# DLRM tower: the last tile's layer 2 sums move to layer 2's own PSUM bank, and their bias product to an earlier place

## The edit

The last tile's layer 2 sums (`h2_at`) are put in columns 256 to 511 of `ps_h2`, the bank whose columns 0 to 255 hold those of the other tiles, instead of in `ps_feat[:, 1]`. The product that adds b2 there, with `start=True`, is issued at the head of `gram_last`, ahead of the transposes of the first of the two half-tile groups, instead of in `layer_1` of the last tile after the dense product. Between it and the last tile's layer 2 now stands layer 2 of tile 2, in the same bank; its first matmul no longer has `start=True`.

```diff
         def h2_at(t):
-            return ps_h2[:, 0:h2n] if t < nt - 1 else ps_feat[:, 1, 0:m2, :].rearrange("p m b -> p (m b)")
+            return ps_h2[:, 0:h2n] if t < nt - 1 else ps_h2[:, h2n:2 * h2n]
...
             def gram_last(t):
 
+                layer_2_bias(t)
                 transpose_group(t, LAST_GROUPS[0])
...
                 if t + 1 < nt:
                     for k in groups[0]:
                         transpose_group(t + 1, k)
-                if t == nt - 1:
-                    layer_2_bias(t)
                 pe.wait_ge(pairs_dve, n_gb * (t + 1))
                 pe.wait_ge(pairs_act, n_gb * (t + 1))
...
                     last = nc.tensor.matmul(h2_at(t), h1_T[:, c, :], w2_sb[:, c, :],
-                                            start=(c == 0 and t < nt - 1), stop=(c == m1 - 1), skip_group_check=True)
+                                            start=(c == 0 and t < nt - 2), stop=(c == m1 - 1), skip_group_check=True)
                 last.then_inc(h2_mm, 1)
```

## The program it belongs to

```python
e = jnp.stack([tbl_0[ids[:, 0]], ..., tbl_25[ids[:, 25]]], axis=1)
combined = jnp.concatenate([dense_features[:, None, :], e], axis=1)
interactions = jnp.einsum('bnd,bmd->bnm', combined, combined)
z = jnp.concatenate([dense_features, interactions[:, _TRIU_I, _TRIU_J]], axis=1)
h = jnp.concatenate([z, dense_features], axis=1)
h = jnp.maximum(h @ W_top1 + b_top1, 0.0)    # 607 x 512
h = jnp.maximum(h @ W_top2 + b_top2, 0.0)    # 512 x 256
y = h @ W_top3                               # 256 x 1
```

## The kernel as it stood

| | us |
|---|---|
| median of three runs | 107.61 |
| lowest, highest | 107.29, 108.05 |
| profiled execution, its own time | 107.58 |
| its span | 105.8 |
| TensorE matmuls busy | 97.3 (92% of the span) |
| TensorE weight loads busy | 83.9 (79%) |
| VectorE busy | 80.9 (77%) |
| ScalarE busy | 58.4 (55%) |
| GpSimd busy | 68.3 (65%) |
| TensorE's share of the chain that ended last | 74% |

### Profiler output for the unedited kernel

The page is one execution under the profiler, slowest core; times in us unless marked ns, Lnnn a source line. Parts: engine busy times, 40 slices in busy tenths (PEclk is TensorE's granted clock), DMA queues, the critical chain, the costliest instruction groups (busy, mean ns, idle before and its releaser), DMA issues.

```text
span 105.8 us, 2656 instructions
## 1 busy us (share of the span) xinstructions
PE 97.3 (92%) x984; PEld 83.9 (79%) x984; DVE 80.9 (77%) x310; ACT 58.4 (55%) x138; POOL 68.3 (65%) x78
## 2 busy tenths in 40 slices
PE   5998789999999999999939999999999985999991
PEld 4846668888888888888929999999999964897980
DVE  4899999999999689995796939979397891386021
ACT  4275999993983991804761359423592315482200
POOL 5778777777877777877777777777777775000000
PEclk9999999999999999999999999999999999999999
DMA  2998937998959992122211222111221222000000
GB/s 44 313 355 220 401 110 248 385 335 334 394 110 380 373 322 88 36 50 56 53 50 50 62 70 57 50 50 50 56 56 50 57 56 59 8 3 0 6 0 1
DMA packets 6190, 14.26 MB, mean 135 GB/s; under 512 B 1825, under 2 KB 2465, under 8 KB 6177
## 3 DMA queue, kind: packets, MB, share of 16 engines
q1 hardware_dynamic: 4128, 9.89, 27.9%
q0 software_dynamic: 2048, 4.20, 13.7%
HBM read 14.08 MB, written 0.00 MB: 133 GB/s over the span
## 4 chain that ended last, share of the span: by engine, by line
PE 74%; DVE 10%; DMA 8%; issue 3%; SPq 1%; POOL 1%; DVEq 0%
PE ps_gram L405 28%; PE ps_h L497 13%; PE ps_gram L439 13%; DMA stage<-in_tables_onehot 6%; PE ps_feat L417 6%; PE ps_h L524 5%; DVE pairs L292 4%; DVE onehot L561 3%; PE ps_h L481 3%; DMA rows<-in_tables_mixed,idx 2%; DVE tbl_lo L618 2%; PE ps_feat L497 2%; PE ps_feat L524 2%; PE ps_feat L424 1%; POOL rows L378 1%
## 5 line engine op out<-in xcount | busy, mean ns | idle before, releaser
L378 POOL DMA_INDIRECT rows<-in_tbl,idx x36 | 37.3, 1037 | 11.0 <-issue 10.7
L378 POOL DMA_INDIRECT rows_direct<-in_tbl,idx x24 | 25.7, 1070 | 7.4 <-issue 7.0
L561 DVE TENSOR_SCALAR onehot<-stage,row_of 128x1024 fp32r<-128x1024 int16 (+1 forms) x44 | 26.3, 662 | 1.0 <-DMA stage<-in_tables_onehot 0.5
L405 PE MATMUL ps_gram<-onehot,tbl_hi 128*128 128x512 f32 x82 | 21.0, 401 | 0.8 <-ACT tbl_hi L698 0.6
L405 PE MATMUL ps_gram<-onehot,tbl_lo 128*128 128x512 f32 x82 | 20.0, 393 | 0.7 <-DVE tbl_lo L618 0.7
L292 DVE COPY pairs<-ps_gram 27x80 f32<-27x80 f32 x64 | 14.9, 232 | 6.5 <-ACT pairs L723 3.6
L497 PE MATMUL ps_h<-pairs,w_sb 128*128 128x128 f32 x140 | 18.1, 277 | 1.7 <-DVE pairs L292 1.7
L405 PEld LDWEIGHTS ps_gram<-onehot,tbl_hi 128*128 128x128 f32 x82 | 15.0, 188 | 5.0 <-ACT tbl_hi L698 1.0
L405 PEld LDWEIGHTS ps_gram<-onehot,tbl_lo 128*128 128x128 f32 x82 | 15.2, 188 | 4.5 <-DVE tbl_lo L618 1.4
L497 PEld LDWEIGHTS ps_h<-pairs,w_sb 128*128 128x128 f32 x140 | 16.6, 192 | 2.3 <-DVE pairs L292 1.9
L439 PEld LDWEIGHTS ps_gram<-feat_T 128*59 128x59 f32 x512 | 14.5, 134 | 1.8 <-issue 1.2
(11 more groups left out here) (53 smaller groups left out, 84.0 us busy)
## 6 DMA issues: line engine op xcount, KB each, us to landing
stage<-in_tables_onehot SPq DMA_DIRECT2D x4, 768.0 KB, 4.7
stage<-in_tables_onehot SPq DMA_DIRECT2D x4, 512.0 KB, 6.0
w_sb<-in_w_sb SPq DMA_DIRECT2D x7, 256.0 KB
stage<-in_tables_onehot SPq DMA_DIRECT2D x1, 640.0 KB, 4.3
rows<-in_tbl,idx POOLq DMA_INDIRECT x36, 2.7
w_sb<-in_W_top SPq DMA_DIRECT2D x1, 512.0 KB
stage<-in_tables_onehot SPq DMA_DIRECT2D x1, 384.0 KB, 3.4
rows_direct<-in_tbl,idx POOLq DMA_INDIRECT x24, 4.7
```

The source lines that it names most:

```text
L378: pool.indirect_dma_start(fetched_rows(t, n), None, table[:, :], bass.IndirectOffsetOnAxis(ap=idx[:, c:c + 1], axis=0),).then_inc(rows_in[ ...
L405: last = nc.tensor.matmul(ps_onehot[:, v % 2, e, :], part_of(v, e + rest)[:, k * P:(k + 1) * P], onehot[:, (CHUNK_AT[v] + c) % n_ring, e, ...
L561: nc.vector.tensor_scalar(onehot_of(v, c), ids_of(v), row_of[:, c:c + 1], None, ALU.is_equal).then_inc(onehot_ready, 1)
```

## On the chip

Change in run time: -0.56%.

| | us |
|---|---|
| before, median of ten (lowest to highest) | 107.83 (107.29 to 108.09) |
| after, median of ten (lowest to highest) | 107.07 (106.58 to 107.91) |
| ratio, with its 95% interval | 0.9944 (0.9918 to 0.9970) |
| profiled execution after, its time and span | 106.76, 104.9 |

By the ratio the kernel after is faster by 0.6% (0.3 to 0.8%), which is 0.6 us of 107.8. The ratio is not the quotient of the two medians, which lie 0.76 us apart. The ratios, and the medians by clock further down, leave out the executions that took over 1.5% longer than the fastest of the same kernel, five in all (109.89 us without the product in the old bank, 108.83 and 109.06 us with three products, 108.77 and 109.91 us with one added to the kernel before), while the single medians of the experiments include them.

What follows compares the result with a forecast made beforehand. TensorE was taken to bound the kernel where the change acts. Taking the bias product off its chain gave 107.61 - 0.6 = 107.0 us, range 106.6 to 107.5 us, with 92% for a change within 1%.

Steps and rivals of the forecast that it cites:

- TensorE alone bounds the end: From the last tile's second gram half at 92.05 us to 103.48 us, the chain of waits stays on TensorE.
- The pair copies would not hold layer 1 up: Copies on VectorE and ScalarE that layer 1 needs end at 95.99 us, 0.36 us before the dense product ends.
- The new bank adds nothing: New bank half adds no wait that shows: last tile's layer 2 starts 4.5 us after VectorE read the other half.
- The size of the gain, 0.6 us: Bias product's 0.62 us between dense product and layer 1 leaves TensorE's chain; nearly all comes back, taken as 0.6 us.
- The product is hidden at its new place, with 0.3 us left: Before the last tile's group 4 transposes, the 0.69 us product fits into TensorE's 0.97 us idle wait for gathered rows.

## Review

### Why the prediction was right, and where it was off

**Main cause.** The forecast was 107.0 us, by taking the bias product off TensorE's chain, and 107.07 us was measured against 107.83 us (ratio 0.9944, 0.9918 to 0.9970). The cause is that product's place: between the dense product and layer 1 it held TensorE, which bounds the end, for 0.82 us. With the product left out and everything else as before, the kernel took 106.90 us against 107.75 us, ratio 0.9918 (0.9875 to 0.9961), and the time from the dense product's end to layer 2's end fell from 7.13 to 6.32 us, as in the kernel after (6.31 us).

**TensorE alone bounds the end: right.** The chain stays on it from the last tile's second gram half through layer 2, and what was taken out there came back whole.

**The pair copies would not hold layer 1 up: right.** They ended at 95.99 us before and at 95.92 us after. After the change layer 1 follows the dense product, which ends at 96.28 us, without a gap.

**The new bank adds nothing: right.** With no product at all the same stretch took 6.32 us with the sums in the old bank and 6.31 us in the new one.

**The size of the gain, 0.6 us: the mis-sized term.** Only the product's own 0.62 us on the chain was counted. It cost 0.82 us there, because the 20 layer 1 matmuls behind it took 2.43 us and take 2.23 us without it. The trace before already showed this: the next 20 took 2.23 us, and the weight load behind the product had 0.33 us of idle time ahead of it. The reason is the product's form: made of 128 rows at the same place, it cost 0.43 us, its weight load started 0.11 us ahead of its matmul, and the kernel took 107.44 us (ratio 0.9956). The other 0.39 us is what a one-row product costs between matmuls of 128 rows. The Trainium skill (TensorEngine Tiling (Array Packing), section "Key Properties") says that a change of tiling mode, not just of tile, drains TensorE. The trace would fit this: around the one-row product the weight loads start with their matmul and not ahead of it, one of them after 0.33 us of idle time. That a one-row product counts as such a change, and that the time is a drain, no run here shows.

**The product is hidden at its new place, with 0.3 us left: right for a TensorE in time, but not in every execution.** In one profiled execution after, the product ended at 87.90 us and the transposes began at 87.99 us, 0.09 us of room: TensorE came to it 0.11 us later than in the trace before, since the gathered rows of the group before had landed later, and the rows for these transposes were there 0.08 us earlier. In another the room was 0.33 us.

The forecast took the 0.97 us of idle time as the same in every execution and as free. It is neither, since it takes up a late TensorE. In a profiled execution of the kernel with the 128-row product at the old place TensorE reached the transposes 1.00 us later than in the trace before, while the gathered rows, which GpSimd fetches at its own pace, came only 0.22 us later: 0.19 us of idle time was left, too little for a product of 0.69 us.

The executions with a mean granted clock of 0.984 instead of 1.00 fit this. In the kernel before they took as long as those at 1.00 (107.92 and 107.88 us). In the kernel after they took 107.63 us against 106.89 us, and with the product merely added to the kernel before at the same place 108.36 us against 107.60 us. So the change gained 0.99 us at clock 1.00 and 0.29 us at 0.984 where both kernels were measured together, and the gain in the median of all executions lies between.

**How near the number came is in part chance.** The forecast started from 107.61 us, the median of three runs, where that of ten is 107.83 us, and the medians lie 0.76 us apart instead of 0.6 us; the two differences nearly cancel. Two things left out of the gain had opposite signs as well: 0.2 us too little for the product's cost at the end, and the loss in the executions at the lower clock, which puts the median of all executions of the kernel after 0.3 us above that of the ones at clock 1.00 (107.07 and 106.78 us). Measured again, with half of the executions at the lower clock, the kernel after took 107.40 us against 107.89 us, ratio 0.9967 (0.9936 to 0.9998).

**Still open.** No profiled execution had a clock of 0.984, so where TensorE loses time in them was not seen, and that it comes late to the transposes is inferred from the times. How late can be estimated from the kernel with the product issued three times at the new place (1.49 us). There the transposes began right behind the products, with no idle time at clock 1.00, and the kernel took 108.29 us, ratio 1.0027: work beyond the idle time is paid in full. The lower clock cost it 0.85 us (108.33 against 107.48 us). That much would fit into 0.97 us of idle time, but not into the 0.09 to 0.33 us that one product leaves.

### What to carry to other kernels

Price a small product on the chain by what stands before and behind it, not by its own row: compare the group behind it with the same group elsewhere (2.43 us against 2.23 us for 20 matmuls), and if it has another number of rows than its neighbours, try it with theirs. Idle time in which an engine waits for gathered rows hides a moved product only in executions where the engine comes in time; the same idle time takes up a late engine, so look at the times of many executions with their clocks, not at one trace alone.

### What the runs showed of the hardware that was not expected

A fp32 product of one row and 256 columns between products of 128 rows cost 0.82 us on the chain, with 128 rows 0.43 us; the weight load itself takes about the same for either (0.18 us for one row, 0.19 us for 128). Three one-row products in a row took 1.49 us, 0.50 us each, where three of 0.43 us would take 1.29 us. The 0.20 us above that is about what a single one-row product costs on the chain above one of 128 rows (0.62 against 0.43 us), so it seems to be paid once, where the number of rows changes.
